# Message-passing kernel on one core: the adjacency block store of the list passes issued by ScalarE instead of SyncE

## The chip, the cores and the metric

The kernel runs on one core of a Trainium2 chip. The metric is the device time of one execution in microseconds (us). Before the change three runs took 6991.51, 6998.76 and 7014.34 us; the median is 6998.76 us.

## The reference

A graph has 3125 nodes with 128 features and 100,000 edges, sorted by destination. Four graph networks follow each other, each added to its input and layer-normalised. The edge count at each pair of nodes is what the change's data are: from it the kernel builds an adjacency matrix that its later layers use.

```python
for i in range(N_LAYERS - 1):            # first network: max over the neighbours
    x = silu(segment_max((x @ Ws[i].T + bs[i])[src], dst, n))   # -inf becomes 0
x = segment_max((x @ Ws[4].T + bs[4])[src], dst, n)
...
out = segment_sum(h[src] * alpha, dst, n)  # attention network, three layers
...
agg = segment_sum(emb[z][row] * W, col, n) # filter network
...
agg = segment_sum((h @ W)[row] * norm, col, n)  # two GCN layers
```

The third attention layer and the two GCN layers work from the matrix of edge counts, padded to 3200 x 3200, that lies in DRAM under the name `adj`.

## The kernel before, in words

The kernel is written by hand for each engine: each engine has its own queue of instructions, in the order of the code, and semaphores tie them together. There is no scheduler. Seven passes over the edges come first, then dense layers on the matrix.

**The list passes.** Passes 1 to 4 (called z = 0 to 3) are the "max" layers. The edges lie in 13 lists of groups, 512 edges each, 208 groups a pass. In group i, ScalarE copies the split node features of the list into one of four buffers `h_stage` (L889; the list's number is read from memory by a `value_load`, L888), TensorE gathers the 512 edge rows by a product with one-hot columns (six matmuls, L1126), VectorE makes a running max over them (the scan, L1814), TensorE transposes that (L1138, in the next iteration, after the next gather), ScalarE copies the transposed rows to one of four buffers `T_sb` (L903, which waits until the rows that were in this buffer four groups ago are stored), and SyncE stores them in `vrow` (L562). ScalarE stages three groups ahead: right behind the copy of group i stands the staging of group i + 3. GpSimd gathers from `vrow` what the lists' ends hold. VectorE takes the max with it in ten steps a pass (`best_of`, L1379).

**The items.** Beside this, 209 "items" add up the edge counts. An item is a piece of up to 896 edges and a window of 32 destinations. Passes z = 1, 2 and 3 handle items 0 to 100 (34, 34 and 33), six groups to an item; the two attention passes handle the other 108. In the six groups of an item VectorE makes seven pairs of one-hot tiles (L1752, L1753, their operations are recorded at L1382), TensorE multiplies them (L1154), and in the last of the six VectorE adds the two PSUM banks to `counts`, that is `aggT` (L1769). `counts` is one column block of the adjacency: 3200 rows by 128 columns in fp32, 1600 KB. Before item n is added, VectorE waits for `item_stored` to reach 16 n, so the previous item's store must be over.

**The store.** `store_block` issues one DMA for each item. It reads the block's number and a flag from memory, waits until the item is added (`item_added`) and issues the DMA with `cond=ends`. The flag is 1 only for the last item of a column block. There are 25 column blocks. With the flag 0 the DMA moves nothing, and only the semaphore goes up. The store reads `counts` in place, hence VectorE's wait.

**Queues.** Before, SyncE's queue holds in this order of groups: the row stores (L562), one a group; every fourth group two loads for the groups ahead (`srt_keep` L554 and `hot_rows` L558); and at the sixth group of an item its `store_block` (L540 to L543). In the attention passes `store_block` stands between the stores of the chunks. With k = pass and i = group, an item m of a pass is added by VectorE in group 6m + 5, and the next one in group 6m + 11.

Of the kernel before, what the change touches and what calls it, by code (L numbers as in the profile page):

```python
# [21 lines left out]
P = 128  # L22
N, E, D = 3125, 100000, 128
NB = -(-N // P)
# [24 lines left out]
NBANK = -(-KEYS // 512)  # L49

TILES = (range(0, 2), range(2, 3), range(3, 5), range(5, 6), range(6, GE), range(0))
IG = len(TILES)
# [18 lines left out]
ZITEMS = [0] + [LEFT // (NZ - 1) + (q < LEFT % (NZ - 1)) for q in range(NZ - 1)]  # L71
ZFIRST = [sum(ZITEMS[:z]) for z in range(NZ)]
# [27 lines left out]
def program(nc, A, out):  # L100
# [4 lines left out]
    with ctx:  # L105
# [3 lines left out]
        def sem(name):  # L109
            return ctx.enter_context(nc.semaphore(name))  # L110

        def dram(name, shape, dt=fp32):
            return nc.dram_tensor(name, shape, dt, kind="Internal").ap()
# [4 lines left out]
        adj = dram("adj", (NP_, NP_))  # L118
# [56 lines left out]
        item_blk = gate[:, NSLOT:2 * NSLOT].bitcast(i32)  # L175
        item_last = gate[:, 2 * NSLOT:3 * NSLOT].bitcast(i32)
# [7 lines left out]
        counts = aggT[:, :]  # L184
# [192 lines left out]
        item_added = sem("item_added")  # L377
        item_stored = sem("item_stored")
# [102 lines left out]
        def _(sp):  # L481
# [56 lines left out]
            def store_block(item):  # L538

                blk = sp.value_load(item_blk[0:1, bass.ds(item, 1)], min_val=0, max_val=NB - 1)  # L540
                ends = sp.value_load(item_last[0:1, bass.ds(item, 1)], min_val=0, max_val=1)
                sp.wait_ge(item_added, NBANK * item + NBANK)
                sp.dma_start(adj.rearrange("(b p) d -> p b d", p=P)[:, :, bass.ds(blk * P, P)],  # L543
                             counts.rearrange("p (b d) -> p b d", d=P), cond=ends).then_inc(item_stored, 16)

            def groups_io(z):

                def bring(q):
                    h, g0 = q % 2, 4 * q
                    if z or q >= 2:  # L550
                        sp.wait_ge(group_ps, z * NGR + g0 - 4)
                        sp.wait_ge(group_v, z * NGR + g0 - 4)
                    at = slice(h * 4 * GR, (h + 1) * 4 * GR)
                    sp.dma_start(keep8[:, at], srt_keep[g0 * GR:(g0 + 4) * GR].rearrange("(o e) -> o e", o=1).to_broadcast([P, 4 * GR])).then_inc(quad_in[h], 16)  # L554
                    if z == 0:
                        sp.dma_start(src8[:, at], srt_src[g0 * GR:(g0 + 4) * GR].rearrange("(o e) -> o e", o=1).to_broadcast([P, 4 * GR])).then_inc(quad_in[h], 16)
                    else:
                        sp.dma_start(hot8[:, 4 * h:4 * h + 4, :], hot_rows[g0:g0 + 4, :, :].rearrange("g p e -> p g e")).then_inc(quad_in[h], 16)  # L558

                def store_rows(i):  # L560
                    sp.wait_ge(group_sb, z * NGR + i + 1)
                    sp.dma_start(vrow[P + i * GR:P + (i + 1) * GR, :].rearrange("(p j) f -> p (j f)", j=4), T_sb[i % 4]).then_inc(row_stored[i % 4], 16)  # L562

                if z == 0:
                    sp.wait_ge(sort_ready, 1)
                    sp.dma_start(srt_src.rearrange("(p e) -> p e", p=QH), src_out).then_inc(sort_stored, 16)
                    sp.dma_start(srt_keep.rearrange("(p e) -> p e", p=QH), keep_out).then_inc(sort_stored, 16)
                    sp.wait_ge(sort_stored, 32)
                    sp.wait_ge(item_step, ITEMS_READY)
                else:  # L570
                    for h in range(2):
                        sp.wait_ge(hot_stored[h], 16 * (NQ // 2))
                for q in range(2):
                    bring(q)
                for i in range(NGR):
                    if z == 0 and i % 4 == 2:
                        q = i // 4
                        sp.wait_ge(hot_made, i + 2)
                        sp.dma_start(hot_rows[4 * q:4 * q + 4, :, :].rearrange("g p e -> p g e"), hot8[:, 4 * (q % 2):4 * (q % 2) + 4, :]).then_inc(hot_stored[q % 2], 16)
                    if i:  # L580
                        store_rows(i - 1)
                    if i % 4 == 3 and i // 4 + 2 < NQ:
                        bring(i // 4 + 2)
                    if i % IG == IG - 1 and i // IG < ZITEMS[z]:
                        store_block(ZFIRST[z] + i // IG)
                store_rows(NGR - 1)

            for k, ps in enumerate(PASSES):
                ct, w, H, base = ps["CT"], ps["W"], ps["H"], ps["slot_base"]
                if kind_max(ps):  # L590
                    groups_io(k - 1)
                    continue
# [218 lines left out]
        def _(act):  # L811
# [55 lines left out]
            def item_keys(k, c):  # L867
# [7 lines left out]
                for t in range(GE + 1):  # L875
                    if t < GE:
                        nc.scalar.activation(key_act[t], iota_n, ACT.Abs, bias=key_col[:, t:t + 1], scale=-1.0).then_inc(key_step, 1)  # L877
                    if t:
                        act.wait_ge(key_step, step + 1 + t)
                        nc.scalar.activation(key_act[t - 1], key_act[t - 1], ACT.Relu, bias=small[:, 30:31], scale=-1.0).then_inc(key_ready, 1)  # L880

            def rows_out(z):

                def stage_list(i):
                    n = z * NGR + i
                    if n >= 4:
                        act.wait_ge(group_ps, n - 3)
                    which = act.value_load(grp_list[0:1, i:i + 1], min_val=0, max_val=NLIST - 1)  # L888
                    nc.scalar.copy(h_stage[i % 4], hsplit[:, bass.ds(which * HW, HW)]).then_inc(group_h, 1)  # L889

                if z == 0:
                    act.wait_ge(lists_step, LISTS_ENDS)
                act.wait_ge(h_sb, NG * (z + 2))
                for i in range(2):
                    stage_list(i)
                for i in range(NGR):
                    n = z * NGR + i
                    if i + 2 < NGR:
                        stage_list(i + 2)
                    act.wait_ge(group_T, n + 1)  # L900
                    if n >= 4:
                        act.wait_ge(row_stored[i % 4], 16 * (n // 4))
                    nc.scalar.copy(T_sb[i % 4], PS[:, 4 + i % 2, :]).then_inc(group_sb, 1)  # L903

            def sort_lows(c, b):

                q = b % 2
                step = (CT0 + 1) * c
                if not (isinstance(c, int) and c < 2):
                    act.wait_ge(sort_added, c * CT0 - CT0)  # L910
                nc.scalar.copy(sort_col[q], pos_act[:, :, bass.ds(c * CT0, CT0)]).then_inc(key_step, 1)
                act.wait_ge(key_step, step + 1)
                for t in range(CT0 + 1):
                    if t < CT0:
                        if t >= 2:
                            act.wait_ge(key_ready, c * CT0 + t - 1)
                        elif t == 0 and not (isinstance(c, int) and c == 0):
                            act.wait_ge(key_ready, c * CT0)
                        nc.scalar.activation(lo_far[t % 2], iota_n[:, 0:LO], ACT.Abs, bias=sort_col[q][:, 1, t:t + 1], scale=sort_col[q][:, 0, t:t + 1]).then_inc(key_step, 1)  # L919
                    if t:  # L920
                        act.wait_ge(key_step, step + 1 + t)
                        nc.scalar.activation(lo_hot_s[q][t - 1], lo_far[(t - 1) % 2], ACT.Relu, bias=sort_col[q][:, 0, t - 1:t], scale=-1.0).then_inc(key_ready, 1)
# [5 lines left out]
            for k, ps in enumerate(PASSES):  # L928
                ct, H, base, kind = ps["CT"], ps["H"], ps["slot_base"], ps["kind"]
                gbase = ps["gath_base"]  # L930
                if kind == "max":
                    rows_out(k - 1)
                    if k < NL0 - 1:
                        for g in range(NG):
                            layer_function(ACT.Silu, k, g)
                    else:
                        norms(k + 1)
                    continue
# [26 lines left out]
                i = ps["ITER"] - 1  # L965
# [1283 lines left out]
```

## Time and profile before

| | us |
|---|---|
| median of three runs | 6998.76 |
| the profiled execution | 7017.84 |
| its span | 7016.1 |
| TensorE busy | 4105.2 (59%) |
| VectorE busy | 5333.2 (76%) |
| ScalarE busy | 3686.1 (53%) |
| GpSimd busy | 3924.3 (56%) |

The profiled execution is 19 us above the median of the runs. The busy times are averages over the whole kernel. The list passes z = 1 to 3 stand between about 2100 and 3812 us of the span. PE is TensorE, PEld its weight load, DVE VectorE, ACT ScalarE, POOL GpSimd and SP SyncE; a "q" behind a name is the engine's own instruction queue.

### The profile page before, as it was taken

What the parts mean: (1) busy time and instruction counts of PE and PEld (TensorE: products, weight loads), DVE (VectorE), ACT (ScalarE), POOL (GpSimd) and SP (SyncE); (2) the same over time, 40 slices, a digit from 0 to 9 for tenths busy, and PEclk for the clock granted to TensorE, in tenths of its full rate; (3) what the DMA queues carried; (4) which work ended last, traced back from release to release, by engine and by line L of the source; (5) the groups of instructions that cost most, each with busy time, mean ns of one, the idle gap of its engine ahead of it and who ended that gap; (6) DMA issues with size and microseconds to landing.
All of it is one profiled execution on the core that took longest, in us unless ns stands there. A gap on an engine that the chain in (4) does not pass through costs nothing.

```text
span 7016.1 us, 91525 instructions
## 1 busy us (share of the span) xinstructions
PE 4105.2 (59%) x17614; PEld 2163.3 (31%) x17778; DVE 5333.2 (76%) x14139; ACT 3686.1 (53%) x5811; POOL 3924.3 (56%) x3913
## 2 busy tenths in 40 slices
PE   1277777667768996897896223333133223229798
PEld 1144444334435554554554000000000000024444
DVE  7887777767778887887897688888588888776622
ACT  0288888634445554554554566666266666405300
POOL 4376766635564664664666777777577777420000
PEclk6577877778879997998998555555555555559899
DMA  4266666568867886886886333433233444364265
GB/s 136 89 222 215 222 214 215 181 183 262 259 215 219 251 255 175 257 257 190 246 267 193 108 114 114 124 111 117 75 114 115 127 116 121 105 267 150 103 234 206
DMA packets 591639, 1252.71 MB, mean 179 GB/s; under 512 B 98658, under 2 KB 318552, under 8 KB 577682
## 3 DMA queue, kind: packets, MB, share of 16 engines
q1 hardware_dynamic: 452642, 929.31, 39.2%
q0 software_dynamic: 138480, 318.26, 18.0%
q14 instruction: 407, 3.33, 0.1%
q8 instruction: 110, 1.80, 0.1%
HBM read 732.89 MB, written 815.78 MB: 221 GB/s over the span
## 4 chain that ended last, share of the span: by engine, by line
DVE 32%; PE 31%; issue 17%; DMA 7%; POOL 5%; ACT 4%; DVEq 3%; SPq 1%; ACTq 0%; POOLq 0%; PEldq 0%
PE PS L1126 11%; DVE GS L1379 6%; DVE tmpr L1379 5%; PE PS L1138 4%; DMA GS<-srt_src 4%; PE PS L1351 4%; PE PS L1154 3%; DVE X L1379 2%; POOL GS L697 2%; DVE xT L1814 2%; PE PS L1322 2%; PE PS L1212 2%; PE PS L1327 2%; DVE GS L1934 2%; ACT X L877 2%
## 5 line engine op out<-in xcount | busy, mean ns | idle before, releaser
L697 POOL DMA_INDIRECT GS<-table,idx x2352 | 2288.2, 973 | 977.4 <-issue 709.9
L1154 PE MATMUL PS<-X,xT 128*128 128x288 bf16 (+1 forms) x1484 | 627.4, 524 | 1490.0 <-ACT X L880 1379.2
L1126 PE MATMUL PS<-GS 128*128 128x512 fp8e4 x4992 | 1305.4, 401 | 101.7 <-issue 66.6
L1814 DVE TENSOR_TENSOR_SCAN xT<-GS,xT,PS 128x512 f32<-128x512 bf16 x828 | 1056.0, 1275 | 257.2 <-PE PS L1126 253.5
L903 ACT COPY GS<-PS 128x512 f32<-128x512 f32 x832 | 487.5, 586 | 881.3 <-PE PS L1138 833.7
L697 POOL DMA_INDIRECT R<-vrow,Hx x600 | 639.1, 1065 | 405.6 <-DMA vrow<-GS 230.3
L697 POOL DMA_INDIRECT ad_e<-vrow,Hx x600 | 647.8, 1080 | 349.7 <-issue 176.5
L889 ACT COPY GS<-GS 128x768 bf16 x832 | 691.3, 832 | 177.3 <-issue 108.8
L1154 PEld LDWEIGHTS PS<-X,xT 128*128 128x128 bf16 x1512 | 106.9, 109 | 2009.6 <-issue 1199.9
L877 ACT ACTIVATE X<-edges,key_col 128x800 bf16<-128x800 int16 x756 | 706.9, 948 | 3.5
L1138 PE MATMUL PS<-ident,xT 128*128 128x128 f32 x3328 | 573.5, 297 | 227.4 <-DVE xT L1814 227.2
L880 ACT ACTIVATE X<-X,small 128x800 bf16<-128x800 bf16 x756 | 705.2, 946 | 0.0
L1126 PEld LDWEIGHTS PS<-GS 128*128 128x128 bf16 x4992 | 500.9, 103 | 648.7 <-issue 183.7
L1138 PEld LDWEIGHTS PS<-ident,xT 128*128 128x128 f32 x3328 | 527.0, 206 | 417.8 <-DVE xT L1814 316.9
L1920 DVE SCALAR_TENSOR_TENSOR GS<-GS,edges 128x128 f32<-128x128 f32 x1568 | 533.9, 340 | 64.7 <-issue 63.6
L1379 DVE TENSOR_TENSOR GS<-tmpr,GS 128x128 f32<-128x128 f32 x1568 | 458.5, 292 | 55.4 <-DVE tmpr L1379 1.9
L1379 DVE TENSOR_TENSOR tmpr<-GS,pc 128x128 f32<-128x128 f32 x1568 | 452.9, 289 | 28.3 <-DVE GS L1379 2.0
L919 ACT ACTIVATE X<-edges,R 128x256 f32<-128x256 int16 x784 | 458.2, 598 | 22.4
L952 ACT ACTIVATE pc<-dc 128x112 f32<-128x112 f32 x104 | 30.8, 296 | 737.6 <-DVE dc L1379 737.6
L1934 DVE SCALAR_TENSOR_TENSOR GS<-PS,edges,GS 128x128 f32<-128x128 f32 x784 | 267.9, 342 | 160.7 <-PE PS L1212 77.5
L1382 DVE TENSOR_SCALAR xT<-edges,aux 128x128 bf16<-128x128 int16 x1463 | 317.8, 263 | 73.6 <-issue 70.2
L1201 PE MATMUL PS<-wd,aux 65*128 65x128 f32 x1568 | 261.1, 332 | 173.6 <-ACT aux L948 166.8
(441 smaller groups left out, 6810.2 us busy)
## 6 DMA issues: line engine op xcount, KB each, us to landing
adj<-aggT SPq DMA_DIRECT2D x209, 1600.0 KB
vrow<-GS SPq DMA_DIRECT2D x832, 256.0 KB, 2.7
GS<-adj SPq DMA_DIRECT2D x100, 1600.0 KB, 7.6
runs<-GS SPq DMA_DIRECT2D x112, 952.0 KB, 4.8
GS<-srt_keep SPq DMA_DIRECT2D x208, 512.0 KB, 5.7
GS<-hot_rows SPq DMA_DIRECT2D x156, 512.0 KB, 7.7
runs<-GS SPq DMA_DIRECT2D x112, 448.0 KB, 3.6
runs_cf<-GS SPq DMA_DIRECT2D x112, 448.0 KB, 4.8
```

The source lines that it names most:

```text
L697: gp.indirect_dma_start(out=dst, out_offset=None, in_=src, in_offset=bass.IndirectOffsetOnAxis(ap=ix, axis=0)).then_inc(s, 16)
L877: nc.scalar.activation(key_act[t], iota_n, ACT.Abs, bias=key_col[:, t:t + 1], scale=-1.0).then_inc(key_step, 1)
L880: nc.scalar.activation(key_act[t - 1], key_act[t - 1], ACT.Relu, bias=small[:, 30:31], scale=-1.0).then_inc(key_ready, 1)
L889: nc.scalar.copy(h_stage[i % 4], hsplit[:, bass.ds(which * HW, HW)]).then_inc(group_h, 1)
L903: nc.scalar.copy(T_sb[i % 4], PS[:, 4 + i % 2, :]).then_inc(group_sb, 1)
L919: nc.scalar.activation(lo_far[t % 2], iota_n[:, 0:LO], ACT.Abs, bias=sort_col[q][:, 1, t:t + 1], scale=sort_col[q][:, 0, t:t + 1]).then_in ...
L1126: ins = nc.tensor.matmul(PS[:, i % 4, :], h_stage[i % 4][:, (m * SPLIT + q) * D:(m * SPLIT + q + 1) * D], hot[i % 8][:, m * GR:(m + 1) * G ...
L1138: ins = nc.tensor.transpose(PS[:, 4 + i % 2, j * P:(j + 1) * P], V_sb[i % 4].rearrange("p (e j) -> p j e", j=4)[:, j, :], ident[:, :])
L1154: ins = nc.tensor.matmul(PS[:, bank + j, 0:n_col], lo_hot[:, t, :], keys[t][:, 512 * j:512 * j + n_col], start=(t == 0), stop=(t == GE - 1))
L1379: return vec.tensor_tensor(o, a, b, op)
L1814: vec.tensor_tensor_scan(V_sb[b], keep_row[i % 8], PS[:, b, :], V_sb[(i - 1) % 4][:, GR - 1:GR] if i else -BIG, ALU.min, ALU.max).then_inc ...
L1920: return vec.scalar_tensor_tensor(o, p, kk, g, op0, op1)
```

## The change

`store_block` for items 0 to 100 leaves SyncE's queue. ScalarE gets its own copy of it, and calls it in the fourth group of the item that follows (i % 6 == 3), behind the copy of group i to `T_sb`, for the item before. The attention passes keep theirs on SyncE. The reads, the wait and the DMA of the store are the same.

```diff
@@ SyncE, groups_io
                     if i % 4 == 3 and i // 4 + 2 < NQ:
                         bring(i // 4 + 2)
-                    if i % IG == IG - 1 and i // IG < ZITEMS[z]:
-                        store_block(ZFIRST[z] + i // IG)
                 store_rows(NGR - 1)
@@ ScalarE
+            def store_block(item):
+
+                blk = act.value_load(item_blk[0:1, item:item + 1], min_val=0, max_val=NB - 1)
+                ends = act.value_load(item_last[0:1, item:item + 1], min_val=0, max_val=1)
+                act.wait_ge(item_added, NBANK * item + NBANK)
+                act.dma_start(adj.rearrange("(b p) d -> p b d", p=P)[:, :, bass.ds(blk * P, P)],
+                              counts.rearrange("p (b d) -> p b d", d=P), cond=ends).then_inc(item_stored, 16)
+
             def rows_out(z):
@@
                     nc.scalar.copy(T_sb[i % 4], PS[:, 4 + i % 2, :]).then_inc(group_sb, 1)
+                    if i % IG == 3 and 1 <= i // IG <= ZITEMS[z]:
+                        store_block(ZFIRST[z] + i // IG - 1)
```

SyncE's queue in pass z = 1, from the row stores of the first groups on, before. Each `DMA vrow` is the store of one group; L540 to L543 is `store_block`.

```order
L554 DMA GS<-srt_keep 128x2048 [waits group_v,group_ps]
L558 DMA GS<-hot_rows 128x4x1024
L562 DMA vrow<-GS 128x512 [waits group_sb] x2
L540 TENSOR_LOAD edges
L540 ISA x2
L541 TENSOR_LOAD edges
L541 ISA x2
L543 ISA [waits item_added]
L543 DMA adj<-aggT 128x25x128
L562 DMA vrow<-GS 128x512 [waits group_sb] x2
L554 DMA GS<-srt_keep 128x2048 [waits group_v,group_ps]
```

The same place of SyncE's queue in the changed kernel.

```order
L562 DMA vrow<-GS 128x512 [waits group_sb] x3
L554 DMA GS<-srt_keep 128x2048 [waits group_v,group_ps]
L558 DMA GS<-hot_rows 128x4x1024
L562 DMA vrow<-GS 128x512 [waits group_sb] x4
L554 DMA GS<-srt_keep 128x2048 [waits group_v,group_ps]
L558 DMA GS<-hot_rows 128x4x1024
```

Gone are six rows between two row stores; nothing else of the queue moved.

ScalarE's queue in pass z = 1 around the copy of group 9 (item 0), before: the copy to `T_sb` (L903), then the staging of group 12 (L888, L889).

```order
L903 COPY GS<-PS 128x512 [waits row_stored1,group_T]
L888 TENSOR_LOAD Hx [waits group_ps]
L888 ISA x2
L889 ISA
L889 COPY GS<-GS 128x768
L903 COPY GS<-PS 128x512 [waits row_stored2,group_T]
```

The same place in the changed kernel, whose lines have other numbers: L909 is the copy, L894 and L895 are the staging, L882 to L885 the added `store_block`.

```order
L909 COPY GS<-PS 128x512 [waits row_stored1,group_T]
L882 TENSOR_LOAD edges
L882 ISA x2
L883 TENSOR_LOAD edges
L883 ISA x2
L885 ISA [waits item_added]
L885 DMA adj<-aggT 128x25x128
L894 TENSOR_LOAD Hx [waits group_ps]
L894 ISA x2
L895 ISA
L895 COPY GS<-GS 128x768
L909 COPY GS<-PS 128x512 [waits row_stored2,group_T]
```

The six rows now stand between the copy of group 6m + 9 and the staging of group 6m + 12. ScalarE's queue issued no DMA before.

## Rows read from the trace of the kernel before

**Rows 1.** Busy time by stage: list passes z = 1, 2, 3, then attention passes.

```profile
core 0: us, PE busy (x) PEld busy (x) DVE busy (x) ACT busy (x) POOL busy (x), PEclk, DMA share, GB/s
2100.00:2640.00 540.00, 476.96 (x2528) 287.25 (x2574) 459.88 (x786) 296.11 (x420) 317.18 (x299) 0.95 0.80 239
...
3275.00:3812.00 537.00, 474.79 (x2498) 284.16 (x2542) 446.04 (x749) 295.07 (x417) 317.68 (x301) 0.95 0.83 249
```

**Rows 2.** Waits in 2000 to 3830 us: who waited for whom, us, times, longest.

```profile
DVE xT L1814 <- PE PS L1126: 241.1, 312, 14.4
...
DVE aggT L1769 <- DMA adj<-aggT: 4.0, 3, 2.0
...
ACT GS L903 <- PE PS L1138: 590.0, 592, 15.3
...
ACT GS L903 <- DMA vrow<-GS: 42.5, 11, 14.3
```

**Rows 3.** Timeline of an ordinary item, VectorE's add to the next add.

```profile
2128.28 1.15 DVE L1769 SCALAR_TENSOR_TENSOR aggT<-aggT,edges,PS 128x512 f32 x2
...
2130.57 0.11 SPq L543 DMA_DIRECT2D adj<-aggT  x1
...
2138.51 0.59 ACT L903 COPY GS<-PS 128x512 f32<-128x512 f32 x1 [0.65 <-PE PS L1138]
...
2139.15 0.83 ACT L889 COPY GS<-GS 128x768 bf16 x1
...
2140.76 1.46 PE L1126 MATMUL PS<-GS 128*128 128x512 fp8e4 x6
...
2141.34 1.15 DVE L1769 SCALAR_TENSOR_TENSOR aggT<-aggT,edges,PS 128x512 f32 x2
...
2142.41 1.27 DVE L1814 TENSOR_TENSOR_SCAN xT<-GS,xT,PS 128x512 f32<-128x512 bf16 x1
...
2143.74 0.56 PEld L1138 LDWEIGHTS PS<-ident,xT 128*128 128x128 f32 x4 [0.25 <-DVE xT L1814]
```

**Rows 4.** SyncE's queue, lines of the store in list passes: ns min/median/max.

```profile
L540 SPq TENSOR_LOAD <-edges x101: 262/273/549, 2128.5 to 3780.0; - x101
L541 SPq TENSOR_LOAD <-edges x101: 262/283/972, 2129.4 to 3780.6; - x101
L543 SPq DMA_DIRECT2D adj<-aggT x101: 85/85/400, 2130.6 to 3784.4; - x101
```

**Rows 5.** The same line L540 in 2502 to 2504.5 us.

```profile
L540 SPq TENSOR_LOAD <-edges x1: 262/262/262, 2502.1 to 2502.1; - x1
```

**Rows 6.** Timeline around the store of item 25, a block's last.

```profile
2503.51 0.40 SPq L543 DMA_DIRECT2D adj<-aggT  x1
...
2503.96 10.15 SPq L562 DMA_DIRECT2D vrow<-GS  x4
...
2515.39 1.17 DVE L1769 SCALAR_TENSOR_TENSOR aggT<-aggT,edges,PS 128x512 f32 x2 [1.01 <-DMA adj<-aggT]
2515.98 0.59 ACT L903 COPY GS<-PS 128x512 f32<-128x512 f32 x1 [5.51 <-DMA vrow<-GS]
...
2517.95 2.74 PE L1126 MATMUL PS<-GS 128*128 128x512 fp8e4 x6 [4.08 <-ACT GS L889]
...
2520.48 1.06 PE L1138 MATMUL PS<-ident,xT 128*128 128x128 f32 x4
...
2521.34 2.69 PE L1126 MATMUL PS<-GS 128*128 128x512 fp8e4 x6
...
2523.87 0.63 PE L1138 MATMUL PS<-ident,xT 128*128 128x128 f32 x4
```

**Rows 7.** Timeline of SyncE's queue at the last such store, item 95.

```profile
3705.36 0.40 SPq L543 DMA_DIRECT2D adj<-aggT  x1
3705.80 9.30 SPq L562 DMA_DIRECT2D vrow<-GS  x4
```

**Rows 8.** Waits in 2789 to 2812 us, around the store of item 39.

```profile
ACT GS L903 <- DMA vrow<-GS: 5.2, 1, 5.2
```

**Rows 9.** Waits in 3705 to 3728 us, around the store of item 95.

```profile
ACT GS L903 <- DMA vrow<-GS: 5.8, 1, 5.8
```

**Rows 10.** The matrix read back, one block of 1600 KB: median us to landing.

```profile
GS<-adj SPq DMA_DIRECT2D x100, 1600.0 KB, 7.6
```

**Rows 11.** The row store and ScalarE's own read of a value: ns min/median/max.

```profile
L562 SPq DMA_DIRECT2D vrow<-GS x624: 319/320/7913, 2119.1 to 3807.6; - x156
...
L888 ACTq TENSOR_LOAD <-Hx x624: 272/280/1441, 2111.3 to 3801.8; - x156
```

**Rows 12.** One step of `best_of` on VectorE, in the timeline at 2402 us.

```profile
2402.43 3.48 DVE L1379 TENSOR_TENSOR X<-X,R 128x3200 f32<-128x3200 f32 x1
```

## The prediction, written before the changed kernel ran

> **What bounds the kernel now.** I read the table of busy time by stage first, as the change touches only the list passes z = 1 to 3. In each of them TensorE is busy some 475 of some 540 us and VectorE some 450 at a granted clock of 0.95; ScalarE is busy 296 [rows 1]. So TensorE leads, VectorE is close behind it, and ScalarE has room on average. The waits say the same: the scan waits 241.1 us for the gather matmuls, ScalarE's copy 590.0 us for the transposes, and DMAs are waited for little, 42.5 us by ScalarE for row stores and 4.0 us by VectorE for the adjacency store [rows 2].
>
> The timeline of an ordinary item gives the rhythm: adds at 2128.28 and 2141.34, so 13.06 us for six groups, one group 2.2 us. In it TensorE hardly stops: the one wait marked at the end is 0.25 us for the scan [rows 3].
>
> **How many stores move data.** The flag is set for the last item of each of the 25 column blocks. From the destinations that the reference draws and the way they are cut in items I worked out which ones these are: in the list passes items 25, 39, 50, 60, 69, 78, 86 and 95, that is 8 of 101. The trace agrees: the issue of the store takes 85 ns in the median and 0.40 us where it moves data, first at 2503.51 and last at 3705.36 [rows 4, 6, 7], and 8 of 101 issues are that long. Call them true stores, the other 93 empty.
>
> **Term 1, what leaves SyncE.** A true store fills SyncE's path: the row stores behind it take 10.15 us for four at item 25 and 9.30 us at item 95, where one takes 0.32 us in the median and 7.91 at most [rows 6, 7, 11]. The rows' buffers then come free late, and ScalarE waits: 5.51 us at item 25, 5.2 at item 39, 5.8 at item 95 [rows 6, 8, 9]. At the other five no such wait shows. TensorE then starves for 4.08 us, and its next gather takes 2.74 instead of 1.46 us [rows 6, 3]: at the lower of the two clock levels, 1.2 GHz, after a pause in which it did nothing. Behind it this went on for one more gather (2.69) and a transpose (1.06 against 0.63) [rows 6], so 1.28 + 1.23 + 0.43 = 2.9 us were lost in all. If the change removes it, it gives back the three waits, 16.5 us, and 3 x 2.9 = 8.7 us of slow clock: 25 us. VectorE's 4.0 us lie in the same stretches and are not added. Bounds: 0, if the row stores are held up by the moved store all the same, and 42.5 + 4.0 = 46.5 us, if every such wait is its doing. I take 25. SyncE's reads and issues themselves (some 1.5 us an item) free a queue that mostly waits for ScalarE, and are worth nothing.
>
> **Term 2, the later store and VectorE's wait.** This is the largest. Before, the store of item m is issued 2130.57 - 2128.28 = 2.3 us behind its add, and some 10.8 us stay before the next add, which needs it landed. After, it is issued behind ScalarE's copy of group 6m + 9. In the ordinary item that copy starts at 2138.51, 10.2 us behind the add [rows 3]. The two reads run beside the copy. On SyncE the same instructions take from 2502.1, start of the first read, to 2503.51, start of the DMA: 1.4 us [rows 5, 6]. So the DMA goes out at 10.2 + 1.4 = 11.6 us, and the next add is due at 13.06: 1.4 us of room.
>
> For an empty store this is enough, since nothing is moved. For a true one VectorE stalls by the landing time less 1.4 us. The landing isn't in the rows directly. From below I bound it by the block of equal size read back, 7.6 us [rows 10]. From above: item 25's store was issued at 2503.51, and VectorE's wait for it ended at 2515.39, after 11.9 us, with loads and row stores in the same queue [rows 6]. I take 8.5, near the lower one: the store stands alone in ScalarE's queue, and while VectorE stalls little else is fetched. The stall is then 8.5 - 1.4 = 7.1 us (6.2 to 10.5).
>
> What is queued behind VectorE's wait is the add, then the scan of group 6m + 12; TensorE's transposes wait for that scan, and stand in its queue ahead of the next gathers, so it stops within one group. Nothing is left to catch up with, as TensorE is what bounds the stage. Behind such a pause comes the slow clock again, 2.9 us. One true store costs 7.1 + 2.9 = 10.0 us, eight of them 80 us. Bounds: 8 x 6.2 = 50 without the clock's part, and 8 x (10.5 + 2.9) = 107.
>
> **Term 3, ScalarE's queue.** The staging of group 6m + 12 now stands behind two reads, a wait long met and an issue. SyncE took from 2502.1 to 2503.5 + 0.09, so 1.46 us with an empty store. The staging copy moves from 2139.15 to 2140.61 and ends at 2141.44 instead of 2139.98; the gather that needs it began at 2140.76 [rows 3]. So this gather is 0.78 us late with the 0.1 us between. TensorE had 0.25 us of waiting for the scan right behind it, so some 0.53 us an item are lost. Thirty of the items hold a step of best_of, 3.48 us of VectorE work [rows 12], during which TensorE waits anyway, and make up for it; at true stores it lies under the stall. That leaves about 63 x 0.53 = 33 us. Bounds: 0, if ScalarE's slack takes all of it up, and 101 x 1.46 = 147, if none. I take 33, next to the row of the ordinary item.
>
> The Trainium skill, in "DMA: Bandwidth & Descriptors", section "Latency and other measured facts", puts a floor of about 600 ns under such a read of a value. The trace has 273 and 280 ns in the median [rows 4, 11], less than half of it. By the page two reads would cost 0.65 us more an item, and the sum would be some 41 us higher; the rows decide.
>
> **Sum.** 80 + 33 - 25 = +88 us on the profiled execution's 7017.84. That execution stands 19 us above the median of the runs, so for the median I start from 6998.76: 7087 us.
>
> **Rivals.** First, the same, but term 3 hides: ScalarE is busy only 296 of 540 us, and waits 590.0 us for transposes, so it could catch up. Against it: the gather's room is 0.7 us, the delay 1.46. Then 80 - 25 = +55: 7054 us.
>
> Second, the true store still blocks the row stores, though issued by another engine, and lands at the upper bound. The long row stores [rows 11] could be the mark of a path that both queues share, and the DMA share is already 0.80 to 0.83 [rows 1]. Then nothing comes back, the stall is 10.5 + 2.9 = 13.4 us, and the sum 107 + 33 = +140: 7139 us. The Trainium skill, in "DMA: Bandwidth & Descriptors", section "Issuing engines are not separate DMA queues", says that DMAs of all issuing engines run on the same 16 DMA engines and interleave, so that another issuer saves only sequencer time. By that rule the waits behind a true store would stay in part, and the store would land later beside them; this is the rival's mechanism, worked out above from rows.
>
> Third, and on the other side: faster. VectorE's stall would have to be taken up. It waits 241.1 us for gathers in three passes [rows 2], 2.4 us an item, and with the whole of term 1's upper bound freed, a landing short of 1.4 + 2.4 = 3.8 us would make the kernel faster by up to 46 us: 6953 us. It decides at that landing time; the rows have 7.6 at least.
>
> Fourth, no change: the reads hide, the landing is at 7.6 and the clock stays up, so 50 - 46.5 = +3: 7002 us. This needs all three ends at once.
>
> **How the numbers follow.** Forecast 0.42, first rival 0.24, second 0.21, no change 0.07, faster 0.06. A measurement of this kernel tells 0.3%, 21 us, from no change. The first three cases are slower; about 0.01 of the near ones is left for them to fall within it, so slower 0.86, same 0.08, faster 0.06. The range reaches below the first rival to 7025 (term 3 at 0, term 1 at its full 46.5, 80 us for the stores, less a few us for a shorter landing) and above the second to 7165, for a longer landing or a larger share of term 3.
>
> **What would show it.** VectorE's L1769 would wait for the adjacency store 8 times, some 7 us each, about 55 us in sum instead of 4.0. The gather would wait for the staging copy at the third group behind each empty store, by half a microsecond. The interval of ordinary items would be 13.6 instead of 13.06 us. The copy's wait for row stores would fall from 42.5 us to some 26. The forecast is wrong if VectorE's wait stays at a few us, if ScalarE's staging isn't late, or if the attention passes, which the change doesn't touch, move.

## The result, and the profile after

The changed kernel took 7117.93 us in the median of four runs (7110.55 to 7129.26), against 6995.95 us of four runs before on the same chip. The ratio is 1.0171 (95% interval 1.0147 to 1.0194), so about 120 us slower (103 to 136). The forecast was 7087 us with a range of 7025 to 7165: the direction and the range held, but +88 was forecast and +120 came.

The page of the profile after: TensorE and VectorE are as busy as before, only the span is longer.

```profile
span 7112.0 us, 91527 instructions
PE 4093.6 (58%) x17614; PEld 2163.8 (30%) x17778; DVE 5333.1 (75%) x14139; ACT 3669.2 (52%) x5811; POOL 3917.8 (55%) x3913
q10 hardware_dynamic: 25728, 13.11, 0.6%
```

The last line is new: ScalarE's own DMA queue, q10, moved 13.11 MB, which is the eight column blocks of 1.6 MB that the forecast counted.

The time went to the list passes z = 1 to 3. Between its first and its last scan, each pass took 517.8, 528.4 and 524.8 us in the first profile of before (510.8, 518.7 and 519.2 in a second one) and 539.8, 569.7 and 572.2 us after. Busy time by stage, for windows of these passes (columns as in [rows 1], which holds before):

```profile
2100.00:2640.00 540.00, 465.58 (x2499) 280.47 (x2543) 448.85 (x762) 285.20 (x412) 309.62 (x295) 0.97 0.81 237
3325.00:3898.00 573.00, 467.61 (x2489) 281.74 (x2531) 444.41 (x746) 284.60 (x411) 309.37 (x295) 0.95 0.80 232
```

In the last pass TensorE does its 468 us of work in 573 us and not in 537. No engine has become busier: this is waiting. The waits after, in 2000 to 3930 us (those of before are [rows 2]), say for what:

```profile
DVE aggT L1777 <- DMA adj<-aggT: 88.5, 8, 13.3
PE PS L1134 <- ACT GS L895: 100.6, 97, 1.9
ACT GS L909 <- DMA vrow<-GS: 0.9, 1, 0.9
ACT GS L895 <- issue: 148.7, 184, 2.8
ACT GS L895 <- PE PS L1134: 107.5, 63, 2.1
```

VectorE waits eight times, 88.5 us in all, for the adjacency store (4.0 before). TensorE's gather waits 97 times, 100.6 us, for the staging copy (18 times, 23.5 us before). ScalarE hardly waits for row stores any more (42.5 before). The last two lines are ScalarE's idle time ahead of its staging copy, together 256 us against 83 before. That is 173 us more, 1.7 us an item: it is the place where the added instructions stand.

An ordinary item of the changed kernel, with an empty store (the lines are L909 for the copy to `T_sb`, L885 for the store, L895 for the staging, L1134 for the gather; [rows 3] is its partner):

```profile
2493.69 0.59 ACT L909 COPY GS<-PS 128x512 f32<-128x512 f32 x1 [0.64 <-PE PS L1146]
...
2495.18 0.09 ACTq L885 DMA_DIRECT2D adj<-aggT  x1
...
2496.32 0.83 ACT L895 COPY GS<-GS 128x768 bf16 x1 [2.04 <-issue]
2496.52 1.15 DVE L1777 SCALAR_TENSOR_TENSOR aggT<-aggT,edges,PS 128x512 f32 x2
...
2497.21 1.47 PE L1134 MATMUL PS<-GS 128*128 128x512 fp8e4 x6 [1.11 <-ACT GS L895]
...
2498.72 1.28 DVE L1822 TENSOR_TENSOR_SCAN xT<-GS,xT,PS 128x512 f32<-128x512 bf16 x1 [1.05 <-PE PS L1134]
```

The store goes out 1.49 us behind the copy's start. The staging copy starts 2.63 us behind it, where in [rows 3] it started 0.64 us behind: 1.99 us later, not 1.46. Over 99 items the two distances are 2.50 and 0.64 us in the median, so the copy comes 1.86 us later. TensorE waits 1.11 us, then VectorE's scan 1.05 us.

The store of item 25, which moves data ([rows 6] is its partner):

```profile
2508.54 19.45 SPq L562 DMA_DIRECT2D vrow<-GS  x4
2509.26 0.40 ACTq L885 DMA_DIRECT2D adj<-aggT  x1
...
2523.48 1.17 DVE L1777 SCALAR_TENSOR_TENSOR aggT<-aggT,edges,PS 128x512 f32 x2 [12.63 <-DMA adj<-aggT]
...
2525.90 1.13 PE L1146 MATMUL PS<-ident,xT 128*128 128x128 f32 x4 [11.08 <-DVE xT L1822]
...
2528.15 2.77 PE L1134 MATMUL PS<-GS 128*128 128x512 fp8e4 x6
```

The 19.45 us are mostly waiting: each of the four row stores takes 0.32 us to issue, where the one behind the store took up to 7.91 before [rows 11]. Issued at 2509.26, the store releases VectorE at 2523.48, after 14.2 us. TensorE stands still for 11.08 us, and its next gather takes 2.77 us and not 1.47. The granted clock (the share of full speed behind the busy times) was 0.50 there, the lower level, and 0.98 from 2531 us on:

```profile
2528.15:2530.90 2.75, 2.75 (x8) 1.18 (x7) 0.41 (x2) 0.38 (x1) 2.14 (x3) 0.50 0.81 177
2531.00:2533.00 2.00, 2.00 (x13) 1.23 (x12) 2.00 (x5) 1.40 (x2) 1.39 (x3) 0.98 0.92 264
```

### The profile page after: what moved, and what is told of

Same layout as the page of the kernel before. It is cut to its first block, busy times and chain, and to the rows that moved or that the text cites. A ratio compares the mean times of both kernels' runs of the same rounds, so it can differ in the third digit from the quotient of the medians.

```text
span 7112.0 us, 91527 instructions
## 1 busy us (share of the span) xinstructions
PE 4093.6 (58%) x17614; PEld 2163.8 (30%) x17778; DVE 5333.1 (75%) x14139; ACT 3669.2 (52%) x5811; POOL 3917.8 (55%) x3913
## 3 DMA queue, kind: packets, MB, share of 16 engines
q10 hardware_dynamic: 25728, 13.11, 0.6%
## 4 chain that ended last, share of the span: by engine, by line
DVE 32%; PE 31%; issue 17%; DMA 7%; ACT 5%; POOL 5%; DVEq 3%; ACTq 1%; SPq 1%; POOLq 0%; PEldq 0%
PE PS L1134 11%; DVE GS L1387 7%; DVE tmpr L1387 5%; PE PS L1146 4%; PE PS L1359 4%; DMA GS<-srt_src 4%; PE PS L1162 3%; PE PS L1220 2%; DVE X L1387 2%; DVE xT L1822 2%; PE PS L1330 2%; PE PS L1335 2%; DVE GS L1942 2%; POOL GS L695 2%; PE PS L1209 1%
## 5 line engine op out<-in xcount | busy, mean ns | idle before, releaser
L1134 PE MATMUL PS<-GS 128*128 128x512 fp8e4 x4992 | 1282.0, 395 | 160.9 <-ACT GS L895 109.8
L909 ACT COPY GS<-PS 128x512 f32<-128x512 f32 x832 | 487.0, 585 | 826.6 <-PE PS L1146 818.5
L895 ACT COPY GS<-GS 128x768 bf16 x832 | 691.3, 832 | 347.3 <-issue 183.8
L1134 PEld LDWEIGHTS PS<-GS 128*128 128x128 bf16 x4992 | 492.1, 102 | 712.2 <-ACT GS L895 150.7
L960 ACT ACTIVATE pc<-dc 128x112 f32<-128x112 f32 x104 | 30.8, 296 | 740.8 <-DVE dc L1387 740.8
```

The lines of the kernel that those rows point to most:

```text
L1134: ins = nc.tensor.matmul(PS[:, i % 4, :], h_stage[i % 4][:, (m * SPLIT + q) * D:(m * SPLIT + q + 1) * D], hot[i % 8][:, m * GR:(m + 1) * G ...
```

## The experiments

The time of a run is given against the runs of the kernel before on the same chip. The us behind a ratio are the ratio's, and the bracket is its 95% interval; the difference of the two medians is up to 8 us away from it. A diff is against the changed kernel where the store is ScalarE's, and against the kernel before otherwise. Two theories stood at the start. **L**: the place is what costs, since a late store makes VectorE wait, and ScalarE's queue adds a smaller cost at each item. **Q**: the queue is what costs, and stores from ScalarE are dear wherever they stand. Later ones are named where they come in.

### The store early, still on ScalarE

```diff
-                    if i % IG == 3 and 1 <= i // IG <= ZITEMS[z]:
-                        store_block(ZFIRST[z] + i // IG - 1)
+                    if i % IG == IG - 1 and i // IG < ZITEMS[z]:
+                        store_block(ZFIRST[z] + i // IG)
```

> The store stays on ScalarE's queue, but behind the copy of group 6m+5, in the group that adds the item, as it stood on SyncE. Theory L (the late place makes VectorE wait, and ScalarE's queue costs 0.65 us an ordinary item): the DMA goes out some 2.9 us behind the add instead of 12.6 to 15.6, so it has 10 us to land; VectorE's wait for it falls from 88.5 us to between 0 and 20 (with the landing times of 7.5 to 14 us seen so far), and the cost of the reads on ScalarE stays, so 20 to 60 us above before in all. Theory Q (a data-moving store is dear because it comes from ScalarE's queue, wherever it stands): the stalls stay near 8 x 10 us and the time stays within 30 us of the changed kernel, 90 to 120 us above before.

Measured: 7070.28 us against 6997.13, ratio 1.0114 (1.0096 to 1.0132), +80 us. Its waits, in 2000 to 3930 us:

```profile
DVE aggT L1777 <- DMA adj<-aggT: 27.3, 3, 10.4
PE PS L1134 <- ACT GS L895: 82.7, 94, 2.2
```

VectorE's waits fall from eight to three, but not to the few us of before, though the store has 10 us to land. The gather's waits for the staging stay. The three are items 25, 39 and 95, whose stores took about 20 us to land (the table below). L's direction holds; both its numbers were too small, and 80 us lies between the two theories.

### The store late, on SyncE

```diff
-                    if i % IG == IG - 1 and i // IG < ZITEMS[z]:
-                        store_block(ZFIRST[z] + i // IG)
+                    if i % IG == 3 and 1 <= i // IG <= ZITEMS[z]:
+                        store_block(ZFIRST[z] + i // IG - 1)
```

> The store stays on SyncE, but is issued late, at the fourth group of the next item, for the item before (behind the row store of group 6m+8). Theory L: the DMA goes out some 10.2 us behind the add, which leaves about 2.9 us; VectorE waits 8 x (10 to 12.5 - 2.9) = 57 to 77 us, ScalarE's queue costs nothing, and the kernel is 55 to 95 us above before. Theory Q: with SyncE as the issuer VectorE's wait stays under 10 us and the time within 15 us of before.

Measured: 7036.47 us, ratio 1.0054 (1.0037 to 1.0071), +38 us. Its waits:

```profile
DVE aggT L1769 <- DMA adj<-aggT: 51.4, 8, 10.0
ACT GS L903 <- DMA vrow<-GS: 4.0, 3, 1.9
```

Eight waits of 6.4 us with SyncE as the issuer: the late place alone makes them, Q is out as the only cause. L gave too much: 57 to 77 us of waiting and 55 to 95 us in all. The net is smaller than the wait, and the copy's wait for row stores falls from 42.5 to 4.0 us although the store is still in SyncE's queue, where the issue of the row store behind it still takes up to 8.1 us. So these waits can go without a move to another queue. The likely reading is that while VectorE stands still nobody needs the buffers, and the old wait lies under the new one.

### ScalarE's reads alone

The kernel before with this behind the copy:

```diff
+                    if i % IG == 3 and 1 <= i // IG <= ZITEMS[z]:
+                        item = ZFIRST[z] + i // IG - 1
+                        act.value_load(item_blk[0:1, item:item + 1], min_val=0, max_val=NB - 1)
+                        act.value_load(item_last[0:1, item:item + 1], min_val=0, max_val=1)
+                        act.wait_ge(item_added, NBANK * item + NBANK)
```

> The kernel before, its store on SyncE untouched, and beside it the two reads and the (long met) wait of the store in ScalarE's queue behind the copy of group 6m+9, without a DMA. Theory L: the staging copy of group 6m+12 comes 1.1 us late instead of 1.46 or more; the gather's slack of 0.78 takes up 0.68 of it, so 0.1 to 0.4 us an ordinary item and 5 to 30 us in all, VectorE's wait for the store stays at about 4 us. Theory H (ScalarE's added instructions hide, the 37 us seen in ordinary items are from the DMA traffic or the pace of SyncE): within 5 us of before.

Measured: 7033.43 us, ratio 1.0053 (1.0037 to 1.0070), +37 us. TensorE's gather waits for the staging copy 98 times:

```profile
PE PS L1131 <- ACT GS L889: 60.1, 98, 5.7
DVE aggT L1774 <- DMA adj<-aggT: 4.9, 3, 2.0
```

H is out: two reads and a met wait in ScalarE's queue cost some 37 us (26 to 49) with no DMA in that queue. That is above the 5 to 30 us that L gave, though the interval reaches them. The staging copy comes 1.13 us later in the median here and 1.86 us in the changed kernel.

### The store early and ahead of the copy's wait

```diff
+                    if i and i % IG == 0 and i // IG <= ZITEMS[z]:
+                        store_block(ZFIRST[z] + i // IG - 1)
                     act.wait_ge(group_T, n + 1)
...
-                    if i % IG == 3 and 1 <= i // IG <= ZITEMS[z]:
-                        store_block(ZFIRST[z] + i // IG - 1)
```

> The store on ScalarE's queue in the first group of the next item, ahead of the copy's wait for the transposes: it stands where ScalarE would be idle, some 3.5 us behind the add. Theory L: the reads run beside the staging copy and in the idle time ahead of the copy, so they cost 0 to 10 us; the store has 9.5 us to land, so VectorE waits 0 to 25 us; SyncE's row stores aren't queued behind the store, worth 10 to 25 us. In all -25 to +25 us against before. Theory Q: stalls of several us at each of the 8 data-moving stores, 40 us or more above before.

Measured: 7026.39 us, ratio 1.0043 (1.0029 to 1.0057), +30 us (20 to 40), just above L's range, and under Q's 40. Its waits:

```profile
DVE aggT L1777 <- DMA adj<-aggT: 41.6, 6, 11.2
PE PS L1134 <- ACT GS L895: 13.3, 14, 2.1
```

The gather's waits for staging are gone (13.3 us, 23.5 before). But VectorE waits 41.6 us, where L gave 25 at most, for stores that went out 3 to 4 us behind the add, some 1 us later than SyncE issued them for 4.0 us of waiting.

### No data-moving stores, before and after

```diff
+                link(vec.memset(ii[:, 0:LEFT], 0.0))
                 link(vec.tensor_copy(item_last, ii))
...
+            for c in range(8):
+                sp.dma_start(adj.rearrange("(b p) d -> p b d", p=P)[:, :, c * P:(c + 1) * P],
+                             ad_flat.rearrange("p (b d) -> p b d", d=P)).then_inc(zero_stored, 16)
...
```

The three waits for `zero_stored` are raised to match. Both kernels leave the edge counts of eight column blocks out.

> The kernel before with the flag of items 0 to 100 set to 0, so that none of the eight data-moving stores of the list passes moves data; their eight column blocks are filled with zeros once at the start (so the numbers of edges there are left out, and the start is longer by some tens of us; the stages to compare are the list passes z = 1 to 3). Theory L: in these passes all that the eight stores cost before goes, 15 to 29 us. Theory N (the long row stores behind them were hidden): under 5 us.

> The changed kernel with the same flags at 0 and the same filling. What is left of the change is ScalarE's queue alone. Theory L: VectorE's wait for the store is 0, ordinary items stay at 13.06 + 0.65 us and more, and the passes z = 1 to 3 are 30 to 45 us longer than in the before kernel without data, 85 to 100 us shorter than in the changed kernel. Theory Q (empty stores from ScalarE are dear by themselves): 60 us or more above the before kernel without data.

Measured: before without data 6975.02 us, ratio 0.9965 (0.9952 to 0.9979); after without data 7043.03 us, ratio 1.0064 (1.0049 to 1.0080), both against 6998.95. The gather's waits for the staging copy, first in the before kernel without data, then in the changed one without data:

```profile
PE PS L1129 <- ACT GS L892: 6.9, 7, 1.8
```

```profile
PE PS L1137 <- ACT GS L898: 95.0, 100, 1.6
```

These two split the whole, as shares of the time before (the filling at the start is in both and cancels in the first; the brackets put the two intervals together as independent):

- ScalarE's queue with empty stores: 1.0064 - 0.9965 = 0.99%, 69 us (55 to 84).
- the eight data-moving stores after: 1.0171 - 1.0064 = 1.07%, 75 us (55 to 95).
- the same eight before: 1 - 0.9965 = 0.35%, 24 us (15 to 34), inside L's 15 to 29.

69 + 75 - 24 = 120 us, the measured difference, as it must be: the three are differences of the same ratios. The filling adds to both kernels without data, so the last two are lower bounds by the same amount, which no run measured; their difference, 51 us, isn't touched. L gave 30 to 45 us for the first and Q 60 us or more: here Q was nearer, in size, though the next run shows that its reason isn't right.

The traces show where the time of the eight stores lies. In the changed kernel the intervals from add to add that hold such a store are 87 us longer, all eight together, than in the same kernel without data, and the eight intervals behind them 8 us. In the kernel before these are 6 and 27 us (3 and 26 in a second profile): there the cost comes one item later, where ScalarE waits for the rows' buffers. The copy's wait for row stores falls from 42.5 to 4.2 us without the data.

### The store late on ScalarE, ahead of the copy's wait

```diff
+                    if i % IG == 3 and 1 <= i // IG <= ZITEMS[z]:
+                        store_block(ZFIRST[z] + i // IG - 1)
                     act.wait_ge(group_T, n + 1)
...
                     nc.scalar.copy(T_sb[i % 4], PS[:, 4 + i % 2, :]).then_inc(group_sb, 1)
-                    if i % IG == 3 and 1 <= i // IG <= ZITEMS[z]:
-                        store_block(ZFIRST[z] + i // IG - 1)
```

> The changed kernel with the store in the same group (i % 6 == 3), but ahead of the copy's wait for the transposes instead of behind the copy, so that its reads run beside the staging copy and in ScalarE's idle time. Theory S (the two costs add: some 70 us for instructions ahead of the staging copy, some 50 us net for the late data-moving stores): the first goes, VectorE's wait stays at 75 to 95 us, ordinary items return to 13.06 to 13.3 us, and the kernel is 40 to 65 us above before. Theory T (ScalarE's added instructions cost the same wherever they stand): within 20 us of the changed kernel, 100 us or more above before.

Measured: 7024.02 us against 6982.07, ratio 1.0072 (1.0055 to 1.0089), +50 us. Its waits:

```profile
DVE aggT L1777 <- DMA adj<-aggT: 66.3, 8, 12.4
PE PS L1134 <- ACT GS L895: 8.6, 8, 2.3
```

S holds for the time, and T is out. Against the changed kernel this gives back 1.0171 - 1.0072 = 0.99%, 69 us (49 to 90). That it equals the 69 us above is in part chance, as two things changed: the added instructions no longer stand ahead of the staging copy, and the store goes out some 2 to 5 us earlier, so that VectorE's wait falls by 22 us, to under the 75 to 95 that S gave. Between the two profiles the intervals from add to add shrank by 84 us, of which 57 lie in those without a data-moving store and 27 in the eight with one. Ordinary items are back at the pace of before: 13.28 us in the median, against 14.24 in the changed kernel and 13.33 before.

### The changed kernel with small loads

```diff
+                    if z:
+                        sp.dma_start(keep8[:, h * 4 * GR:h * 4 * GR + 256], ...to_broadcast([P, 256])).then_inc(quad_in[h], 16)
+                        sp.dma_start(hot8[:, 4 * h:4 * h + 1, 0:512], hot_rows[g0:g0 + 1, :, 0:512]...).then_inc(quad_in[h], 16)
+                        return
```

> The changed kernel, but SyncE's loads of the one-hot groups in z = 1 to 3 are cut from 512 + 512 KB to a sixteenth or less (so the products of these passes are with old groups). Theory C (a data-moving store on ScalarE's queue lands after 12.5 us instead of 9.9 because it shares the DMA engines with SyncE's loads and row stores, which before were queued behind it): VectorE's wait for it falls from 88.5 us to 45 to 65, 6 to 8 us a store. Theory R (ScalarE's queue is slower as such): it stays at 80 us or more.

Each load is cut from 512 to 64 KB in this edit, an eighth and not the sixteenth that the expectation names. Measured: 7035.40 us, ratio 1.0054 (1.0035 to 1.0072; two runs). VectorE's wait:

```profile
DVE aggT L1781 <- DMA adj<-aggT: 56.8, 8, 9.3
```

From 88.5 to 56.8 us, inside C's 45 to 65. The time fell by some 82 us against the changed kernel, far more than these 32 us, so smaller loads help elsewhere too, and only the landing is read from this run.

The packets in the traces say more. For the eight data-moving stores of each kernel the table has the mean time from the issue to the last of the 3200 packets, the data that all queues moved in that time (the store itself is 1.64 MB), how much of it was SyncE's other transfers, and the rate of the whole.

| store | landing, us | moved, MB | SyncE's others, MB | GB/s |
|---|---|---|---|---|
| before | 9.4 (7.2 to 11.7) | 3.0 | 1.0 | 318 |
| late on SyncE | 9.4 | 3.0 | 1.0 | 325 |
| the changed kernel | 12.2 (9.3 to 14.4) | 3.5 | 1.4 | 285 |
| late on ScalarE, ahead of the copy's wait | 12.1 | 3.7 | 1.6 | 307 |
| the changed kernel, small loads | 8.5 | 2.5 | 0.6 | 296 |
| early on ScalarE | 14.4 (8.6 to 21.7) | 4.3 | 2.2 | 298 |
| early on ScalarE, ahead of the copy's wait | 15.5 (11.9 to 20.6) | 4.7 | 2.6 | 304 |

The rate differs by an eighth, the amount by nearly a factor of two: a store lands late when more goes past it. In SyncE's queue what is issued behind the store has to wait; from ScalarE's queue the store has it beside itself. So R as it stands is out. Something of it may be left, as all rates are a little lower with the store on ScalarE (285 to 307 against 318 and 325): from before to the changed kernel both the larger amount and the lower rate make up about half of the 2.8 us. Row stores still run beside the store here, so their part isn't told apart from the loads', and no run has small loads with the store on SyncE.

### The store in five pieces on SyncE

Each piece is five of the 25 row blocks, one a group from the add on; in the second version the pieces stand 2, 2 and 1 to a group.

```diff
+                    if i % IG == IG - 1 and i // IG < ZITEMS[z]:
+                        store_piece(ZFIRST[z] + i // IG, 0)
+                    if i % IG < 4 and 1 <= i // IG <= ZITEMS[z]:
+                        store_piece(ZFIRST[z] + i // IG - 1, i % IG + 1)
...
```

> The store back on SyncE, cut in five pieces of 320 KB in five successive groups from the add on, so that each row store stands behind 320 KB at most and the last piece has some 3 us to land. Theory L: the pieces behind a row store hold it up by 1 to 2 us, ScalarE's four buffers take that up, the copy's waits for row stores fall from 42.5 us to under 30, VectorE's wait for the store is under 10 us, and the kernel is 5 to 25 us faster than before. Theory P (what costs before is the 1600 KB as such, or the last piece lands late): within 10 us of before, or slower by up to 20.

Measured: 7030.34 us against 6998.95, ratio 1.0046 (1.0032 to 1.0060), +32 us. Its waits:

```profile
DVE aggT L1782 <- DMA adj<-aggT: 42.2, 8, 9.9
ACT GS L916 <- DMA vrow<-GS: 12.3, 9, 2.6
```

The copy's waits fell to 12.3 us, inside L's, but VectorE waits 42.2 us for the last piece and not under 10, so L is out. P has the direction and the reason (the last piece lands late), while +32 us (22 to 42) is above the 20 that it allowed.

> SyncE's store in five pieces as before, but two in the group of the add, two in the next and one in the one after, so the last goes out some 6 us behind the add and not 10. If the pieces failed by the last one's late landing alone: VectorE's wait falls from 42.2 us to under 10, the copy's waits for row stores stay under 25 us, and the kernel is 0 to 20 us faster than before. If any split costs (issues, order among row stores): at before or up to 25 us above it.

Measured: 6981.15 us against 6982.07, ratio 0.9997 (0.9988 to 1.0006). No difference, and no gain: at the edge between the two cases, with both waits above the 10 and 25 us of the first. Its waits:

```profile
DVE aggT L1784 <- DMA adj<-aggT: 11.3, 8, 3.4
ACT GS L918 <- DMA vrow<-GS: 30.8, 16, 9.5
```

The two waits trade against each other: 4.0 + 42.5 before, 42.2 + 12.3 with late pieces, 11.3 + 30.8 with early ones. What the data-moving stores cost before, at least 24 us, wasn't got back by any version that moves the data.

### The kernel before once more

> The kernel before once more, for a second profile. If the first profile was ordinary, the passes z = 1 to 3 take 518, 528 and 525 us again within 5 us each, and VectorE's wait for the store is 4 us; if it was odd, the stages that differ say how far one profile's stages may be trusted.

Measured: ratio 1.0004 (0.9994 to 1.0014). The passes took 510.8, 518.7 and 519.2 us, 5.6 to 9.7 us less than in the first profile, so outside the 5 us expected; VectorE's wait for the store was 3.5 us and the copy's for row stores 49.1. The stages of one profile can be off by nearly 2%. That is why the split above rests on ratios of timed runs. Sums of intervals and of waits, which come from one profile a kernel, are uncertain in the same way, and carry an argument only where they differ by tens of us.

## Why the prediction was right, and where it was off

**Count of data-moving stores: right.** Eight, seen as 13.11 MB on the new queue and eight waits.

**Term 2, VectorE's wait: right in kind, the landing too short.** The wait was there at every one of the eight. The room was as forecast: 1.4 us, and 1.5 to 1.6 us in the trace at seven of the eight (2.6 at the other). The step that failed is the landing of 8.5 us, and under it "the store stands alone in ScalarE's queue, and while VectorE stalls little else is fetched". It stood alone in its queue, but 1.4 MB of SyncE's passed beside it, and the last packet came after 12.2 us. The upper bound of 11.9 was passed by item 25 with 14.2. The second half of the sentence has something to it: beside the stores of items 25, 39 and 95 SyncE moved 1.6 MB in some 14 us while VectorE stalled, and 3.8 MB in some 20 us in the early version. So the wait was 11.1 us each, 88.5 in sum, where 7.1 and 55 were forecast. What was forecast behind it, 2.9 us of slow clock each, came out smaller: the intervals behind the eight are 1.0 us longer each (8 us in all, from one profile of each kernel). In the traces the eight stores cost 87 + 8 = 95 us, in the timed pair 75 (55 to 95) and the filling on top, against the forecast's 80: a wait too short and a slow clock too long nearly cancelled, which is luck.

**Term 1, what comes back: right in size.** 25 us forecast, at least 24 (15 to 34) measured as the price of the eight stores before, and 29 to 33 in the traces. The reason was right as far as the runs tell: with the store gone from SyncE's queue the longest issue of a row store in the list passes falls from 7.9 to 1.5 us:

```profile
L562 SPq DMA_DIRECT2D vrow<-GS x624: 319/320/1492, 2102.6 to 3900.4; - x156
```

But a second reason was missed, VectorE's stall. Late on SyncE the row store behind is still held up for 8.1 us, and ScalarE still waits only 4.0 us in all. Either is enough, and in the changed kernel both hold. With the store on ScalarE ahead of the copy's wait, 14.0 and 16.0 us of waiting for row stores are left, but not behind data-moving stores: the three waits of 5 us there are gone. The forecast also left 26 us of such waits in place, and 0.9 stayed. Those away from the stores hang on them too, as they went with the data (4.2 us left); how isn't shown.

**Term 3, ScalarE's queue: the mis-sized one.** 33 us forecast, 69 (55 to 84) measured. Three parts of the step fell. The delay was taken from one item on SyncE, 1.46 us; the staging copy comes 1.86 us later in the median. The reads, the wait and the empty issue are as long as forecast there (1.42 us in the median). More than half of the rest is the staging's own read right behind the DMA: 640 ns in the item above and 553 in the median of the 101, where such reads take 285:

```profile
L894 ACTq TENSOR_LOAD <-Hx x1: 640/640/640, 2495.3 to 2495.3; - x1
```

The items with a step of best_of were to absorb the delay, and didn't: between the two kernels without data they grew by 0.8 us each in the mean, and the ordinary ones by the same 0.8. And the cost was charged to 63 items (66, as three of the thirty with a step also hold a data-moving store), while TensorE waited for the staging at 97 of 101. The rows had the delay and the gather's room of 0.78 us; for all 101 items that is 101 x (1.46 - 0.78) = 69 us. That it meets the measured size is luck in part, as with the true delay of 1.86 it would be 109. What TensorE waits isn't all lost: in the pair without data its waits for the staging grew from 6.9 to 95.0 us, by 88, and the time by 69.

**The first rival fell** (term 3 hidden: 69 us instead of 0). **The second rival** was half right: the landing went past its upper bound, since SyncE's transfers went on beside the store. The Trainium skill, in "DMA: Bandwidth & Descriptors", section "Issuing engines are not separate DMA queues", says that DMAs started by different engines run on the same 16 DMA engines and interleave. The trace agrees: 1.4 MB of SyncE's passed during a landing of 12.2 us, and all queues together moved 285 GB/s, not more than the 318 of before. But the row stores' waits did go, so "nothing comes back" was wrong. Its sum, +140, lay 20 us above the result, and the forecast of +88 lay 32 us below it. **Faster and no change** had nothing for them: the shortest landing in the changed kernel was 9.3 us, and the 3.8 that it needed never came near.

**The signs named ahead**: eight waits (right), 7 us each (11.1), the gather waiting half a microsecond for the staging (1.0 us each, 97 times), ordinary items at 13.6 us (14.24 in the median after, 13.33 before), the copy's wait at 26 us (0.9, wrong). What follows the list passes didn't move: 3210 us before, 3212 in a second profile, 3213 after.

## What to carry to other kernels

An instruction in an engine's own queue costs nothing only where that engine is idle at that place, not on average: 101 times two reads and an empty store cost 69 us behind the copy, and one instruction earlier the ordinary items ran at the pace of before. Before moving a DMA, look up who waits for its landing and how much time is left from the new place to that wait; here 1.4 us of room for a landing of 9 or more decided the sign at once. For the landing, count what else will move meanwhile, and not only the size of the transfer. And a wait that shows in the profile need not come back in full: one can lie under another, as the row stores' did under VectorE's when SyncE issued the store late.

## What the runs showed of the hardware that was not expected

A transfer of 1600 KB landed in 9.4 us when later transfers of the same queue had to stand behind it, and in 12.2 us from a second queue beside them. With the loads beside it cut, it took 8.5 us. All queues together moved 285 to 325 GB/s during the landings of all these kernels, so here the second queue gave the large transfer a smaller part of a rate that was no higher. Early on ScalarE this was costlier still, up to 21.7 us: VectorE waited 27.3 and 41.6 us, with 9 to 10 us to land, where SyncE's store at nearly the same time cost it 4.0.

In one queue the price is paid by what stands behind: the issue of the row store behind a data-moving store took 3.9 to 7.9 us before, where it takes 0.32 us in the median. And a value read right behind a DMA issue on ScalarE took 553 ns in the median of 101, twice the 285 of all such reads.
